# Other static orders of the same steps on four engines, in a two-layer recurrent kernel on eight cores

### What is the reference?

```python
# layer 1, attention: per head, a state S of 128 x 128
q = short_conv(x @ Wq.T); k = short_conv(x @ Wk.T); v = short_conv(x @ Wv.T)    # 4 taps, then silu
q = scale**2 * rmsn(q);  k = scale * rmsn(k)
g = -exp(A_log) * softplus(x @ Wfa.T @ Wfb.T + dt_bias);  beta = sigmoid(x @ Wb.T)
def step(S, inputs):
    q_t, k_t, v_t, g_t, b_t = inputs
    S = S * exp(g_t)[..., None]
    delta = b_t[..., None] * (v_t - einsum('bhd,bhdv->bhv', k_t, S))
    S = S + k_t[..., None] * delta[:, :, None, :]
    return S, einsum('bhd,bhdv->bhv', q_t, S)
out = rmsn(o) * o_norm_w * sigmoid(x @ Wga.T @ Wgb.T);   s = out @ Wo.T
# layer 1, feed-forward: all four experts are computed, one is taken
h = gelu(x @ W1[e] + b1[e]);  y = h @ W2[e] + b2[e];  g = silu(y[argmax(x @ Wg + bg)])
x = x + s * g
```

### What does the change do?

All orders but those of `layer0` are written anew, on the four engines. The first turn has a list of its own, `FIRST`, where before it used `TURN` without the steps marked "-". The steps themselves are untouched, apart from these: the unread products are two in `TURN` (H0b, H1c; before H0b, H1c, H4a), two in `LAST` (H0b, H1c; before H0a, H0b, H1a, H1b, H1c), and two in `FILL` (j14c, H0u; before j5c, j14c, H0u); the table loads of ScalarE (e, h) stand at other places.

```diff
--- before.py
+++ after.py
@@ -129,38 +129,46 @@
 
 
 TURN = {
-    "pe": """L1a -C0d -C0s L1b -C1r +Pa -C1d Va H0b -C1s -C2r X1 -C2d L2a -C2s -C3r +Pk G1 -C3d L2b L3a -C3s -C4r
-        -C4d H1c -C4s L3b -C5r X2 -C5d Vb -C5s +Pq -C6r L4a -C6d G2 -C6s L4b -C7r L5a -C7d X3 Pg -Oa
-        -Ob G3 +Pv L5b X4 L6a H4a G4 L6b -Na X5 -Nb G5 +M0 +L0a +M2 +L0b -Wa -Wb X6 Ka Kb G6 +M4""".split(),
-    "act": """-C0d Sv e3 L1 -C1d +Ba +Ue -C2d +Ul X1 -C3d H +Pk Va -C4d L2 +F h4 -C5d L3 +Sk X2 Vb -C6d +Pq L4
-        -C7d +Z X3 Pg -Oa +Sq e5 -Ob +Pv L5 X4 +Q L6a L6b -Na X5 -Nb h6 X6 Ka Kb G6""".split(),
-    "dve": """-C0s -C1r G0 Y0 L0 -C1s -C2r L1 -C2s -C3r +E -C3s G1 -C4r +T01 -C4s +T02 -C5r +T03 L2 Y1 -C5s -C6r
-        L3 -C6s G2 -C7r +T11 Y2 +T12 +T13 L4 +D G3 +Sq Y3 +T21 L5 +T22 G4 +T23 Y4 L6a L6b +Dq -Ra
-        -Rb G5 -Wa Y5 -Wb +M3 Eg +M4 Eq""".split(),
+    "pe": """H0b -C0d L1a -C0s L1b -C1r +Pa -C1d -C1s -C2r Va -C2d L2a -C2s X1 -C3r -C3d +Pk -C3s G1 L2b -C4r Vb -C4d
+        L3a -C4s H1c -C5r L3b X2 -C5d L4a -C5s +Pq -C6r G2 -C6d L4b -C6s X3 -C7r L5a -C7d Pg -Oa -Ob G3 +Pv X4
+        L5b L6a -Na G4 L6b X5 -Nb G5 +L0a -Wa +M0 +L0b +M2 -Wb X6 Ka Kb G6 +M4""".split(),
+    "act": """-C0d Sv e3 L1 -C1d +Ba +Ue -C2d +Ul X1 H Va -C3d +Pk L2 -C4d +F X2 -C5d h6 L3 +Sk Vb -C6d X3 +Pq -C7d L4
+        Pg +Z -Oa +Sq e5 -Ob +Pv X4 L5 L6a -Na L6b X5 -Nb h4 X6 Ka Kb G6 +Q""".split(),
+    "dve": """-C0s -C1r G0 L0 -C1s -C2r Y0 -C2s L1 -C3r +E -C3s G1 -C4r +T01 L2 -C4s +T02 -C5r +T03 -C5s Y1 -C6r L3 G2
+        -C6s -C7r Y2 L4 +T11 +T12 +T13 +D G3 +Sq Y3 +T21 L5 +T22 L6a G4 +T23 L6b Y4 +Dq -Ra -Rb G5 -Wa Y5 -Wb
+        +M3 Eg +M4 Eq""".split(),
     "pool": """L1a L1b L2a L2b L3a L3b L4a L4b L5a -Oa -Ob L5b L6a L6b +L0a +L0b +J""".split(),
 }
 FILL = {
-    "pe": """Pa u0 b u1 l0 u2 Pk d0 u3 d1 u4 l1 u5 u6 d2 u7 l2 j5c Pq d3 d4 u8 d5 u9 d6 d7 d8 u10 u11 d9 u12 Pv
-        d10 u13 d11 l3 u14 d12 u15 d13 d14 j14c d15 M0 x L0a H0u M2 L0b M4""".split(),
-    "act": """Ba Ue b Ul v0 v1 v2 m0 Pk v3 v4 e0 m1 F v5 v6 v7 Pq v8 w0 v9 h1 Sk m2 Sq v10 Z v11 Pv w1 Q v12 v13
-        v14 m3 v15 h2 w2 w3 x""".split(),
-    "dve": """E T01 T02 T03 T11 T12 T13 Sq D Dq T21 T22 T23 s0 b x M3 M4""".split(),
-    "pool": """L0a L0b J x""".split(),
+    "pe": """Pa u0 u1 b Pk l0 u2 u3 d0 d1 u4 u5 l1 u6 d2 Pq l2 u7 d3 d4 d5 d6 u8 u9 d7 Pv d8 u10 u11 d9 u12 u13 l3
+        d10 d11 u14 d12 u15 d13 d14 d15 x M0 j14c M2 L0a H0u L0b M4""".split(),
+    "act": """Ba e0 Ue Ul b v0 v1 m0 Pk v2 v3 F m1 v4 Pq v5 v6 w0 v7 Sk Sq v8 m2 Pv v9 v10 v11 m3 v12 w1 Z v13 v14 v15
+        Q w2 w3 h2 h1 x""".split(),
+    "dve": """E T01 T02 T03 b T11 T12 T13 Dq T21 T22 D Sq T23 s0 M3 M4 x""".split(),
+    "pool": """x L0a J L0b""".split(),
+}
+FIRST = {
+    "pe": """H0b +Pa L1a L1b X1 +Pk Va L2a G1 H1c L2b X2 L3a L3b Vb +Pq L4a G2 L4b X3 L5a G3 Pg L5b X4 G4 +Pv L6a X5
+        L6b G5 +L0a +L0b Ka +M0 +M2 X6 Kb G6 +M4""".split(),
+    "act": """Sv H e5 +Ba +Ue e3 L1 +Ul X1 Va +Pk L2 h6 X2 +F L3 Vb +Sk +Pq L4 X3 X4 h4 L5 +Sq +Pv L6a X5 +Z Pg L6b +Q
+        Ka X6 Kb G6""".split(),
+    "dve": """G0 Y0 L0 L1 +E G1 +T01 +T02 L2 +T03 Y1 L3 G2 Y2 L4 +T11 G3 +T12 Y3 +T13 +D G4 Y4 +Sq L5 L6a +T21 +Dq L6b
+        +T22 G5 +T23 Y5 +M3 Eg +M4 Eq""".split(),
+    "pool": """L1a L1b L2a L2b L3a L3b L4a L4b L5a L5b L6a L6b +L0a +L0b +J""".split(),
 }
 LAST = {
-    "pe": """-C0d H0a -C0s -C1r L1a L1b -C1d -C1s H0b -C2r -C2d X1 H1a -C2s L2a -C3r H1b -C3d H1c -C3s L2b L3a
-        -C4r G1 -C4d Va L3b -C4s X2 -C5r L4a -C5d G2 -C5s L4b -C6r Vb -C6d X3 -C6s L5a z0 L5b -C7r G3 -C7d u16
-        Pg -Oa X4 -Ob G4 -Na u17 d16 -Nb u18 X5 L6a L6b u19 d17 G5 -Wa d18 u20 X6 -Wb Ka u21 Kb d19 u22 G6 d20
-        C0d d21 C0s z1 u23 C1r u24 C1d l4 C1s u25 C2r d22 C2d d23 C2s u26 C3r d24 C3d l5 C3s u27 l6 C4r u28 C4d
-        d25 C4s u29 C5r u30 Oa C5d d26 C5s d27 C6r d28 C6d u31 l7 C6s d29 Sa C7r Na d30 C7d d31 Sb Ob Ia Nb Wa
-        Ib Wb""".split(),
-    "act": """-C0d L1 -C1d -C2d X1 H h7 -C3d L2 Sv -C4d Va y0 X2 L3 -C5d -C6d Vb X3 L4 -C7d Pg -Oa X4 z0 v16 -Ob
-        L5 z1 v17 e8 -Na v18 L6a X5 v19 e9 L6b -Nb v20 Ka v21 X6 Kb w4 G6 v22 C0d v23 C1d v24 C2d v25 w5 m4 v26
-        C3d m5 v27 m6 C4d C5d v28 Oa v29 C6d v30 v31 m7 e10 w6 Na C7d w7 Ob Nb h11 y1""".split(),
-    "dve": """-C0s -C1r G0 -C1s Y0 -C2r L0 -C2s -C3r L1 -C3s -C4r G1 -C4s L2 Y1 -C5r L3 -C5s G2 -C6r Y2 -C6s L4
-        -C7r G3 Y3 G4 Y4 L5 -Ra L6a G5 -Rb Y5 -Wa Eg -Wb L6b Eq C0s C1r C1s C2r C2s C3r C3s C4r C4s C5r C5s C6r
-        z1 ra C6s C7r s1 Ra s2 rb Rb Wa Wb""".split(),
-    "pool": """L1a L1b L2a L2b L3a L3b L4a L4b L5a L5b -Oa -Ob L6a L6b""".split(),
+    "pe": """L1a -C0d H0b -C0s -C1r L1b -C1d -C1s Va -C2r L2a -C2d X1 -C2s L2b -C3r G1 -C3d H1c -C3s -C4r L3a -C4d
+        L3b -C4s X2 -C5r L4a -C5d G2 -C5s L4b -C6r X3 Vb -C6d G3 -C6s z0 u16 -C7r L5a L5b -C7d X4 Pg -Oa -Ob u17
+        G4 -Na u18 X5 u19 -Nb L6a L6b G5 u20 X6 d16 d17 -Wa -Wb u21 Ka d18 u22 d19 G6 Kb u23 u24 C0d z1 u25 l4
+        C0s d20 C1r d21 C1d u26 C1s u27 C2r d22 C2d d23 C2s d24 C3r d25 u28 C3d u29 C3s l5 C4r u30 C4d l6 C4s
+        d26 C5r Oa C5d Sa Na C5s d27 C6r l7 C6d u31 C6s d28 C7r d29 C7d d30 d31 Ob Sb Nb Ia Wa Ib Wb""".split(),
+    "act": """-C0d Sv L1 -C1d e9 -C2d X1 -C3d H h11 L2 -C4d X2 -C5d y0 L3 Va X3 L4 -C6d Vb -C7d Pg X4 v16 -Oa v17 -Ob
+        L5 v18 X5 v19 h7 e8 L6a L6b -Na -Nb v20 v21 z0 Ka X6 v22 Kb G6 w4 v23 C0d m4 v24 C1d v25 C2d v26 w5 v27
+        C3d v28 v29 m5 C4d Oa C5d m6 w6 C6d v30 v31 m7 e10 C7d Na w7 Ob z1 Nb y1""".split(),
+    "dve": """-C0s -C1r G0 -C1s L0 -C2r Y0 -C2s -C3r L1 G1 -C3s -C4r Y1 -C4s L2 -C5r -C5s G2 L3 -C6r Y2 G3 -C6s Y3 L4
+        -C7r G4 Y4 L5 G5 Y5 L6a -Ra -Rb -Wa Eg L6b Eq -Wb C0s C1r C1s C2r C2s C3r C3s C4r C4s C5r ra C5s C6r C6s
+        C7r s1 s2 Ra rb Rb Wa Wb z1""".split(),
+    "pool": """L1a L1b L2a L2b L3a L3b L4a L4b L5a -Oa L5b -Ob L6a L6b""".split(),
 }
 
 def l1_attention(nc, xn, s_acc, y_out, beta, square, masks, packs, e, x1, out):
@@ -328,19 +336,21 @@
 
         def turns(engine, step):
 
-            def steps(i, p, before=True, behind=True):
+            def steps(i, p):
                 for s in TURN[engine]:
                     if s[0] == "-":
-                        if before:
-                            step(s[1:], i - 1, 1 - p)
+                        step(s[1:], i - 1, 1 - p)
                     elif s[0] == "+":
-                        if behind:
-                            step(s[1:], i + 1, 1 - p)
+                        step(s[1:], i + 1, 1 - p)
                     else:
                         step(s, i, p)
             for s in FILL[engine]:
                 step(s, 0, 0)
-            steps(0, 0, before=False)
+            for s in FIRST[engine]:
+                if s[0] == "+":
+                    step(s[1:], 1, 1)
+                else:
+                    step(s, 0, 0)
             for j in range(ITEMS // 2 - 1):
                 steps(2 * j + 1, 1)
                 steps(2 * j + 2, 0)
```

### What did one profiled run look like?

How to read it: one execution, slowest core, us unless ns; L and a number is a source line. 1 busy time by engine, 2 the same in 40 slices (tenths; PEclk the granted TensorE clock), 3 DMA queues, 4 the chain that set the end, 5 groups by cost and what they waited for, 6 DMA issues and landing times.

```text
span 591.1 us, 21911 instructions; the slowest of 8 cores (583.6 to 591.1 us)
## 1 busy us (share of the span) xinstructions
PE 519.0 (88%) x9535; PEld 338.8 (57%) x9535; DVE 404.9 (68%) x676; ACT 373.4 (63%) x637; POOL 296.8 (50%) x331
## 2 busy tenths in 40 slices
PE   0697769977798899899999989989998997999996
PEld 0353333434466676576667666766665775866553
DVE  6889815485787788768788876877888694324116
ACT  2336869765557665775777577577767755347554
POOL 1000020039749667857876784877677586632000
PEclk9998979997699999999999999999999999589999
DMA  7900000000000000000000000000000002200001
GB/s 222 313 8 1 1 1 1 0 2 3 3 3 3 4 3 3 2 3 4 3 3 3 3 3 4 2 3 4 3 4 2 4 3 81 84 2 1 2 0 37
DMA packets 5376, 12.30 MB, mean 21 GB/s; under 512 B 480, under 2 KB 2592, under 8 KB 4896
## 3 DMA queue, kind: packets, MB, share of 16 engines
q1 hardware_dynamic: 5280, 10.89, 5.8%
HBM read 10.37 MB, written 0.52 MB: 18 GB/s over the span
## 4 chain that ended last, share of the span: by engine, by line
PE 55%; DVE 13%; ACT 8%; issue 8%; POOL 2%; DVEq 0%; SPq 0%; ACTq 0%; POOLq 0%
PE bank L398 42%; PE wide L398 13%; DVE ks L951 2%; DVE aw L934 2%; DVE al L937 2%; ACT aw L816 1%; ACT at L808 1%; ACT at L740 1%; DVE st L1061 1%; PE bank L403 1%; DVE sumt L973 1%; DVE gm L1021 1%; DVE small L976 1%; POOL kq L1144 1%; ACT L701 1%
## 5 line engine op out<-in xcount | busy, mean ns | idle before, releaser
L1144 POOL TENSOR_TENSOR kq<-kq,dec 128x512 f32<-128x512 f32 x96 | 115.0, 1198 | 57.0 <-PE bank L398 54.5
L398 PE MATMUL wide<-xn,packs 128*128 128x512 f32 x128 | 66.9, 648 | 4.0 <-SPq L109 2.9
L398 PE MATMUL bank<-kq,ks 128*32 128x32 f32 (+2 forms) x2944 | 66.3, 209 | 3.9 <-POOL ks L1147 3.6
L398 PEld LDWEIGHTS bank<-kq,ks 128*32 128x32 f32 (+1 forms) x2944 | 54.6, 119 | 21.5 <-issue 8.4
L1147 POOL TENSOR_TENSOR ks<-ks,dec 128x256 f32<-128x256 f32 x96 | 64.8, 675 | 0.0
L846 ACT ACTIVATE dl<-bank 128x128 f32<-128x128 f32 x64 | 17.8, 278 | 63.6 <-PE bank L398 63.4
L1144 POOL TENSOR_TENSOR kq<-kq,al 128x512 f32<-128x512 f32 x16 | 24.6, 1538 | 57.9 <-PE bank L398 57.9
L398 PEld LDWEIGHTS bank<-gm,akk 32*32 32x32 f32 (+1 forms) x2432 | 37.6, 113 | 15.5 <-issue 7.8
L1061 DVE SCALAR_TENSOR_TENSOR st<-st,etot,bank 128x128 f32<-128x128 f32 x48 | 16.4, 342 | 43.3 <-PE bank L398 43.3
L398 PE MATMUL bank<-gm,akk 32*32 32x16 f32 (+2 forms) x2432 | 43.0, 189 | 0.5 <-issue 0.3
L398 PEld LDWEIGHTS bank<-xb,gmc 32*32 32x32 f32 (+1 forms) x2304 | 29.3, 112 | 18.3 <-issue 9.2
(11 more groups left out here) (275 smaller groups left out, 1301.2 us busy)
## 6 DMA issues: line engine op xcount, KB each, us to landing
packs<-in_packs SPq DMA_DIRECT2D x1, 2104.0 KB, 16.9
z_wab<-in_wab SPq DMA_DIRECT2D x1, 1152.0 KB, 10.6
kst<-in_w SPq DMA_DIRECT2D x1, 1024.0 KB, 13.5
vs<-in_w SPq DMA_DIRECT2D x1, 1024.0 KB, 15.5
z_x_tok<-in_x SPq DMA_DIRECT2D x2, 256.0 KB, 6.0
z_x_chan<-in_x_t SPq DMA_DIRECT2D x1, 512.0 KB, 9.6
at<-in_w SPq DMA_DIRECT2D x1, 512.0 KB, 3.8
cq<-in_w SPq DMA_DIRECT2D x1, 512.0 KB, 4.1
```

The lines of the kernel that those rows point to most:

```text
L398: return nc.tensor.matmul(out, lhsT, rhs, start=start, stop=stop, **tile)
L1144: G.tensor_tensor(x, x, ahead[:, part].unsqueeze(1).unsqueeze(3).to_broadcast([P, 2, n // 2, h]), ALU.mult).then_inc(lup, 1)
```

### What were the times without the change?

| | |
|---|---|
| time before, median of 2 runs | 604.33 us (594.93 to 613.72) |
| the profiled execution's own time | 592.9 us |
| its span, slowest core (all cores) | 591.1 us (583.6 to 591.1) |
| mean granted TensorE clock, by core | 0.957 to 0.971 |
| TensorE busy | 519.0 us, 88% |
| VectorE busy | 404.9 us, 68% |
| ScalarE busy | 373.4 us, 63% |
| GpSimd busy | 296.8 us, 50% |

### Did it help?

Run time went up by 1.1%.

The new orders made the kernel slower: 603.51 us median (597.05 to 625.72, 12 runs) against 594.89 us (592.34 to 654.57, 11 runs), a ratio of 1.0111 with a 95% interval of 1.0073 to 1.0149. The profiled execution took 596.9 us, with spans of 586.5 to 595.1 us over the cores and mean granted clocks of 0.952 to 0.968. Medians that lie far above the profiled times, here and in the last two experiments, hold executions in which one die ran at a lower clock; the ratios leave those out.

The account below looks back on a forecast made before the run. TensorE was taken to bound the second layer. Savings of 2 (unread products), 1.5 (gap), 0 to 1 (turns) and 5 us (clock) took 592.9 to 584 us; with new waits 586 was likeliest, range 572 to 601.

Parts of the forecast that it names:

- TensorE bounds the turns: Second layer's middle turns: TensorE busy 46.91 of 50 us, so a new order closes at most about 3 us each.
- The middle turns give 0 to 1 us each: Handoffs between engines (chunk state, difference, delta) remain in the new order, so at most 0 to 1 us a turn.
- Nine fewer unread products save about 4 us, 2 us after waits: One less in each of six turns, three in the last, 0.5 us each: about 4 us, counted as 2.
- 1 to 2 us of the 5.32 us wait for gam: Fill: M2 issued before L0a starts the sums behind gam earlier, regaining 1 to 2 us of the gap.
- About 5 us of the 18.5 us of clock lost at the two ends comes back: Around 133 to 163 us and from 488 us: a quarter to a third of the lost clock regained, about 5 us.
- The 9.9 us at the back: Clock loss right behind 488 to 503 us, at clocks 0.50 and 0.84 with TensorE always busy: 7.5 + 2.4 us.
- The way to the other side: Middle turns: TensorE idles longer, clock falls 10 us once more, 1 us waits in seven turns: 610 us; over 2% slower 0.13.

Follow-up runs that it names:

- the last two experiments: Changed kernel with 32 unread tiny products in the fill: 1.0199; kernel before with many small products per turn: 1.0535, or one large: 602.4 us.

### Why was the prediction wrong?

It said 586 us (572 to 601), a gain of about 1%, and the kernel became 1.1% slower, 603.5 us.

The main cause of the measured outcome is the supply of instructions to TensorE in the turns, the stretches of about 51 us that each work on one head. TensorE gets its program in groups of 256 instructions. The new order of the turn sets the steps made of 32 matmuls or 64, each matmul with its own weight load, so close together that TensorE uses up such a group in as little as 2.4 us, where it took 3.4 us at the same step before. It then stands still for 0.4 to 1.5 us at the end of the group (8.8 us of such waits on the slowest core in all, 1.0 us before), and in 11 of the 24 turns with such a pause, of 40 in the middle of the kernel on the eight cores, the clock is 1.2 instead of 2.4 GHz for 3 to 7 us right behind. Each of these pauses, 46 of over 0.4 us from the second turn on, ended 1.0 to 1.6 us after the end of a packet of instructions. Turns with such a pause took 52.9 us on average, those without 51.3, the kernel before 51.1. With the turn's lists alone put back, the ratio to the kernel before was 0.994 instead of 1.011. With 128 tiny instructions added to each turn of the old kernel, 4.6 us of work in all, it rose to 1.054.

Point by point:

- *TensorE bounds the turns, and a new order can close at most 3 us of each.* Right as far as it goes: TensorE's waits for other engines hardly changed over the five middle turns (14.5 us before, 15.1 us after). It looked only at how much could be won.
- *The middle turns give 0 to 1 us each.* This is the step that failed. They lost 1.1 us each, 5.7 us in five: 2.3 us of pauses at group ends, 4.7 us of clock and 0.6 us of other waits, less 1.9 us in matmuls and overlaps. Of the clock, 3.4 us lie in half-clock stretches that begin 12 us or more into a turn, where the pauses stand; the other 1.3 us begin about 5.5 us into a turn, behind no such pause, and their cause stays open. The prediction took TensorE's work as a sum of durations, in which order does not matter; the number of instructions per microsecond was in no term. That they come in groups could have been read before: 76 packets on the instruction queue, and 9,535 matmuls with as many weight loads.
- *Nine fewer unread products save about 4 us, 2 us after waits.* There were eleven fewer, seven in the turns, three in the last and one in the fill (9,513 matmuls instead of 9,535, two for each), and nothing of a saving can be seen. With ten of them put back the ratio was 1.0125 (1.0037 to 1.0214) against 1.0111.
- *1 to 2 us of the 5.32 us wait for gam ahead of the first turn.* It shrank by 2.8 us, to 2.50.
- *About 5 us of the 18.5 us of clock lost at the two ends comes back.* At the front it did: up to the first turn 8.2 us of lost clock became 4.5, and with the shorter wait the fill ended 4.0 us sooner. The 9.9 us at the back were read from one core, and the loss there was 3.7 us as a mean of the eight. It went up: from the start of the seventh turn to the end, 3.7 us of lost clock became 6.5, and pauses at group ends 3.3 us where there had been 1.0. The seventh turn took 2.0 us longer, the last one as long as before. The longest pause on the slowest core, 2.5 us, ended at 515.7 us, where weights of the late experts moved at 126 GB/s. The packet of instructions that ended it took 0.91 us, no longer than others, but started 2.9 us after the group had been entered, where 0.9 us is the median ahead of it. That the load of the weights held it up is likely from that; no run was made without the load.
- *The way to the other side: less unread work makes TensorE idle, and the clock falls in the middle turns, 610 us.* The fall came, the reason was wrong. It was not the missing products, and for the most part not waits for other engines, but pauses that the old trace hardly had (in 3 of 40 turns, against 24 of 40).

Two things are argued and not shown. That the half clock is caused by the pause rests on how often it follows: in the changed kernel in 0 of 16 turns without a pause and 11 of 24 with one; over the changed kernel and two variants of it (all later instructions shifted by half a group, and the unread products put back) in 76% of the turns with over 1 us of pauses and in 2% of those without; and also at a wait for ScalarE of 1.7 us, which came from moving one step of TensorE alone. And no order was run that keeps the new fill and only loosens the tight places of the new turn; the 0.994 with the old turn's lists shows that the new fill, first and last lists are worth keeping.

### What carries over to other kernels?

When a kernel issues thousands of small matmuls, count instructions and not only microseconds: in this case a stretch in which TensorE took 256 of them (weight loads included) in under 3.4 us was a place where it could run dry, and with the clock behind it a pause cost two to three times its own length (0.8 us of pauses made a turn of 51.0 us 2.2 us longer). Waits named "issue" inside one step are the sign to look for; number the instructions and see whether they stand at multiples of 256 from each other, and whether a packet of the instruction queue ends just ahead of each. A change of order should keep large products between the groups of small ones, and since every instruction added or taken away moves the ends of the groups, such an order has to be judged by how tight it is everywhere, not by where one alignment happens to fall.

### What did the runs show of the hardware?

- TensorE's instructions came in pieces of 16,384 bytes, 256 instructions. Over the eight kernels with traces here, from head 2 on, a piece used up in 2.0 to 2.6 us was followed by a pause of over 0.4 us in 92 of 105 cases, one used up in 2.6 to 3.0 us in 82 of 159, in 3.0 to 3.4 us in 48 of 190, and in 3.4 to 3.6 us in 0 of 128.
- In the middle turns of the changed kernel the packet with instructions started 0.9 us after a piece was entered and took 1.0 us (medians), and after a pause TensorE went on 1.0 to 1.6 us behind a packet's end. After such a pause the next piece was there 2.7 to 3.8 us after the one before had been entered.
- 0.7 us of instructions put in once, far ahead of the turns, moved the ratio from 1.0111 to 1.0199. They add no more work than that, but shift all later piece ends; the intervals just overlap, and the pauses in the traces moved to other turns.
- 4.6 us of tiny products cost 26 us (619.7 against 593 us, profiled execution; 5.4% by the ratio), and about 9 us when the same time was one product per turn (one execution).
